# Constants drawn during the first loads, statistics moved beside the value products, and the last feed-forward products in another order

**Trace summary.** The page is one execution under the profiler, slowest core; times in us unless marked ns, Lnnn a source line. Parts: engine busy times, 40 slices in busy tenths (PEclk is TensorE's granted clock), DMA queues, the critical chain, the costliest instruction groups (busy, mean ns, idle before and its releaser), DMA issues. The chain is left out here.

```text
span 3039.3 us, 59817 instructions
## 1 busy us (share of the span) xinstructions
PE 2845.2 (94%) x23360; PEld 1975.3 (65%) x23360; DVE 2449.3 (81%) x4170; ACT 1569.4 (52%) x3741; POOL 1245.5 (41%) x1411
## 2 busy tenths in 40 slices
PE   6999999997899999999999999997799999999997
PEld 4777777775455555555555555554688888888886
DVE  6888888886788888888888888885687888888875
ACT  6777777776344444444444444443244343443433
POOL 2443444343355555555555555554022221222222
PEclk9999999999899999999999999998899999999999
DMA  3111111111000011011011000003988787887881
GB/s 105 38 49 52 40 49 47 50 38 38 25 25 29 30 34 34 25 34 34 31 34 34 31 28 26 27 27 90 257 186 198 173 200 180 190 196 173 201 188 46
DMA packets 94871, 250.20 MB, mean 82 GB/s; under 512 B 10240, under 2 KB 55936, under 8 KB 78208
## 3 DMA queue, kind: packets, MB, share of 16 engines
q1 hardware_dynamic: 94592, 246.39, 32.0%
HBM read 210.70 MB, written 35.65 MB: 81 GB/s over the span
## 5 line engine op out<-in xcount | busy, mean ns | idle before, releaser
L130 PE MATMUL b_shared<-expert_weights,b_srcT 128*128 128x512 f16 (+1 forms) x4032 | 904.9, 376 | 51.8 <-DVE b_mixed L1031 38.4
L130 PEld LDWEIGHTS b_shared<-expert_weights,b_srcT 128*128 128x128 f16 x4032 | 379.1, 98 | 498.1 <-DVE b_mixed L1031 64.4
L130 PE MATMUL c_acc<-output_weights,expert_weights 128*128 128x256 f16 x4096 | 683.4, 274 | 0.0
L130 PE MATMUL c_acc<-c_output_low,expert_weights 128*128 128x256 f16 x2048 | 561.6, 274 | 21.5 <-DVE expert_weights L1594 21.5
L1690 ACT CAST expert_weights<-c_gated 128x1024 f16<-128x1024 f32 x256 | 259.1, 1012 | 538.7 <-DVE c_gated L1587 317.9
L872 POOL TENSOR_TENSOR b_partial<-b_mixed 128x512 f32<-128x512 f32 x256 | 369.3, 1443 | 246.6 <-DVE b_mixed L1031 231.7
L328 POOL TENSOR_SCALAR a_probs<-a_probs,a_inv_sum 128x256 f32<-128x256 f32 x512 | 258.1, 522 | 437.6 <-DVE a_inv_sum L380 437.6
L130 PEld LDWEIGHTS c_acc<-output_weights,expert_weights 128*128 128x128 f16 x4096 | 403.1, 98 | 50.4 <-issue 0.3
L1170 ACT ACTIVATE b_probs<-b_pair,b_neg_max 128x256 f32<-128x256 f32 x512 | 238.7, 474 | 378.0 <-DVE b_neg_max L1038 378.0
L1594 DVE TENSOR_TENSOR expert_weights<-c_gated,expert_weights 128x1024 f16<-128x1024 f32 x256 | 312.2, 1220 | 101.8 <-ACT expert_weights L1690 97.3
L1587 DVE TENSOR_TENSOR c_gated<-expert_weights,c_headsT 128x1024 f32<-128x1024 f32 x256 | 323.0, 1262 | 58.0 <-DMA expert_weights<-gateT_scratch 42.5
(11 more groups left out here) (135 smaller groups left out, 4776.1 us busy)
## 6 DMA issues: line engine op xcount, KB each, us to landing
expert_weights<-gateT_scratch SPq DMA_DIRECT2D x256, 512.0 KB, 11.6
headsT_scratch<-b_headsT SPq DMA_DIRECT2D x64, 256.0 KB, 2.4
c_headsT<-headsT_scratch SPq DMA_DIRECT2D x32, 512.0 KB, 11.5
a_raw_next<-in_b_weights SPq DMA_DIRECT2D x16, 656.0 KB, 4.1
b_raw_next<-in_c_wo SPq DMA_DIRECT2D x16, 512.0 KB, 4.2
a_x_in<-in_x SPq DMA_DIRECT2D x16, 256.0 KB, 4.4
a_ctx_raw<-in_ctxT SPq DMA_DIRECT2D x16, 256.0 KB, 4.6
a_mask<-in_mask SPq DMA_DIRECT2D x16, 256.0 KB, 2.7
```

The costliest lines, as they stand in the source:

```text
L130: mm = nc.tensor.matmul(out, lhs(a), rhs(b), start=(first and n == 0), stop=(last and n == len(PASSES) - 1))
```

**Timings so far.**

| | before |
|---|---|
| median of 3 runs | 3043.28 us |
| profiled execution | 3041.05 us |
| its span in the trace | 3039.3 us |
| TensorE busy | 2845.2 us (94%) |
| VectorE busy | 2449.3 us (81%) |
| ScalarE busy | 1569.4 us (52%) |
| GpSimd busy | 1245.5 us (41%) |
| TensorE's granted clock, share of full | 0.984 |

**Task.**

```python
# x, ctx: (16, 256, 256); mask: (16, 1, 256, 256); 16 heads of 64
def xattn(q, k, v, mask):                      # Wq, Wk, Wv, Wo
    qh, kh, vh = heads(q @ Wq.T), heads(k @ Wk.T), heads(v @ Wv.T)
    probs = softmax(qh @ kh.T + mask)
    return merge(probs @ vh) @ Wo.T

def layer(src):                                # 8 experts, top 2, for values and outputs
    src = src + moe_attn(src)                  # q, k with rope; gated values; gated output
    src = ln(src) * ln1_g + ln1_b
    src = src + relu(src @ W1 + b1) @ W2 + b2  # 256 -> 1024 -> 256
    return ln(src) * ln2_g + ln2_b

x = x + tanh(g_xattn) * xattn(layernorm(x), ctx, ctx, mask)
x = x + tanh(g_ffn) * layer(layernorm(x))
```

**Patch.** The block ahead of the first stage goes. GpSimd draws the constants at the head of the first stage, the gates are loaded behind the weights, and ScalarE bends them in step 5. In the first stage the value products of the next image move from steps 2, 4, 6, 7 to steps 2, 3, 5, 6, its transposition from step 3 to step 4; the moments and the normalisation move from steps 0 and 1, one image ahead, to steps 5 and 6, two images ahead; the weight split moves from step 5 to step 3 and its rounding to step 1. In the third stage the down products of the second-last image leave the accumulation of the last one and are made after it, in two pieces around the last image's transposition; the last image's down products are made quarter by quarter of the hidden tile; VectorE's and GpSimd's order there follows, and GpSimd's loop over the images is unrolled.

```diff
             if i + 1 < B:
-                if j == 3:
+                if j == 4:
                     names.append(("xT", i + 1, 0))
-                elif j in (2, 4, 6, 7):
-                    names.append(("v", i + 1, (2, 4, 6, 7).index(j)))
+                elif j in (2, 3, 5, 6):
+                    names.append(("v", i + 1, (2, 3, 5, 6).index(j)))
...
+            sp.dma_start(t.gates_raw[:, 0:1], g_xattn.partition_broadcast(P)).then_inc(gates_loaded, 16)
+            sp.dma_start(t.gates_raw[:, 1:2], g_ffn.partition_broadcast(P)).then_inc(gates_loaded, 16)
             load_res(0)
             load_next(0)
+            sp.wait_ge(norm_done, 1)
+            settle(sp, t)
+            load_x(1)
             for i in range(B):
                 if i + 1 < B:
-                    sp.wait_ge(norm_done, i + 1)
-                    settle(sp, t)
-                    load_x(i + 1)
...
+                if i + 2 < B:
+                    sp.wait_ge(norm_done, i + 2)
+                    settle(sp, t)
+                    load_x(i + 2)
...
+            nc.gpsimd.memset(t.ident[:], 0.0).then_inc(ident_cleared, 1)
...
             for g in range(STEPS):
                 i, j = g // PAIRS, g % PAIRS
+                if g == 1:
+                    rstd_of(1)
                 if j == 1 and i + 1 < B:
-                    rstd_of(i + 1)
                     ctx_low(i + 1)
                 normalise_probs(g)
+                if j == 5 and i + 2 < B:
+                    rstd_of(i + 2)
...
-                    if j == 0 and i + 1 < B:
-                        moments_of(i + 1)
-                    if j == 1 and i + 1 < B:
-                        normalise(i + 1)
-                    if j == 5:
+                    if g == 0:
+                        moments_of(1)
+                    if g == 2:
+                        normalise(1)
+                    if j == 5 and i + 2 < B:
+                        moments_of(i + 2)
+                    if j == 6 and i + 2 < B:
+                        normalise(i + 2)
+                    if j == 3:
                         split_next(i)
...
-                    if j == 5:
+                    if j == 1:
                         round_next(i)
+                    if g == 5:
+                        bend_gates()
...
@@ third stage, every engine @@
-            for n in range(STEPS):
-                both(B, 0)(n)
-            for n in range(STEPS, 2 * STEPS):
-                ffn(B - 1, n, 1)
+            tail()
...
@@ third stage, GpSimd @@
-            with pool.Fori(0, B) as i:
-                chain.iteration(i)
-                rstd_of(0, 2 * i + 1, h1_rstd_done)
+            for i in range(B):
+                rstd_of(0, i, h1_rstd_done)
+                if i == B - 1:
+                    rstd_of(1, B - 2, z_rstd_done)
+                    pool.wait_ge(result_done, B - 1)
                 pool.wait_ge(norm1_done, i + 1)
...
-                rstd_of(1, 2 * i + 2, z_rstd_done)
+                if i != B - 2:
+                    rstd_of(1, i, z_rstd_done)
...
@@ third stage, VectorE @@
+            def tail():
+                for i, n in ((B - 1, RESIDUAL), (B - 1, NORM1), (B - 1, H1T_READ), (B - 2, Z), (B - 2, NORM2),
+                             (B - 1, Z), (B - 1, NORM2)):
+                    ffn(i, n, i % 2)
...
@@ third stage, TensorE @@
-                if n == DOWN:
+                if n == DOWN and i < B - 2:
...
+            def down(b, tiles):
+                for n in tiles:
+                    st, f = n // FC, n % FC
+                    mm = product(nc, shared[b][:, st * D:(st + 1) * D],
+                                 lambda a: hidden[:, a, f, st * P:(st + 1) * P], lambda a: w2[:, a, f, :],
+                                 f == 0, f == FC - 1)
+                return mm
+
+            def tail():
+                pe.wait_ge(hidden_done, FC // 2 * (B - 2) + FC // 2)
+                b = jobs.wait_free(pe, B - 2, "out")
+                down(b, range(0, ST * FC - 4))
+                ffn(B - 1, TURN, 1)
+                down(b, range(ST * FC - 4, ST * FC)).then_inc(jobs.done[b], 1)
+                for m in range(FC // 2):
+                    ffn(B - 1, UP + m, 1)
+                b = jobs.wait_free(pe, B - 1, "out")
+                nc.tensor.matmul(shared[b][:], zeros[:, 0:P], zeros[:], start=True, stop=False)
+                for m in range(FC // 2):
+                    pe.wait_ge(hidden_done, FC // 2 * (B - 1) + m + 1)
+                    for st in range(ST):
+                        for f in (2 * m, 2 * m + 1):
+                            mm = product(nc, shared[b][:, st * D:(st + 1) * D],
+                                         lambda a: hidden[:, a, f, st * P:(st + 1) * P], lambda a: w2[:, a, f, :],
+                                         False, st == ST - 1 and f == FC - 1)
+                mm.then_inc(jobs.done[b], 1)
```

More of the change, by code:

```diff
@@ L85, in wait_read @@
         eng.wait_ge(self.free[bank], use + 2)
[L88 to L104, removed]
 def scope(nc, ctx, tag):
@@ L149, in low_part, with phase_cross_attention @@
     return nc.vector.scalar_tensor_tensor(out=dst, in0=src, scalar=scale, in1=high, op0=ALU.mult, op1=ALU.subtract)
-def phase_cross_attention(nc, t, x, ctxT, mask, x1_dram, w, next_source, next_split):
+def phase_cross_attention(nc, t, x, ctxT, mask, g_xattn, g_ffn, x1_dram, w, next_source, next_split):
     with ExitStack() as ctx:
@@ L200, in phase_cross_attention @@
         jobs_high, zeroed = sem("jobs_high"), sem("zeroed")
+        gates_loaded, gates_bent, gates_done = sem("gates_loaded"), sem("gates_bent"), sem("gates_done")
+        ident_cleared, constants_done = sem("ident_cleared"), sem("constants_done")
         turned_high, heads_high = sem("turned_high"), sem("heads_high")
@@ L331, in normalise_probs @@
                 step.then_inc(probs_normed, 1)
+            nc.gpsimd.memset(t.ident[:], 0.0).then_inc(ident_cleared, 1)
+            for e in range(E):
+                nc.gpsimd.memset(t.order[:, e:e + 1], float(E - e))
+            nc.gpsimd.memset(t.minus_half[:], -0.5)
+            pool.wait_ge(ident_cleared, 1)
+            nc.gpsimd.affine_select(out=t.ident[:], in_=t.ident[:], compare_op=ALU.not_equal, fill=1.0, base=0,
+                                    pattern=[[-1, P]], channel_multiplier=1).then_inc(constants_done, 1)
+            pool.wait_ge(constants_done, 1)
             rstd_of(0)
@@ L405, in add_residual @@
                 dve.wait_ge(summed, i + 1)
+                dve.wait_ge(gates_done, 1)
                 dve.wait_ge(res_loaded, 16 * i + 16)
@@ L492, in round_next, with bend_gates @@
                 nc.scalar.activation(next_split[:, HI, i, :], raw_next[:], ACT.Copy, scale=WS).then_inc(next_high, 1)
+            def bend_gates():
+                act.wait_ge(gates_loaded, 32)
+                nc.scalar.activation(t.gates[:, 0:2], t.gates_raw[:], ACT.Tanh).then_inc(gates_bent, 1)
+                act.wait_ge(gates_bent, 1)
+                nc.scalar.activation(t.gates[:, 2:3], t.gates[:, 0:1], ACT.Copy, scale=1 / WS).then_inc(gates_done, 1)
             ctx_high_part(0)
@@ L620, in project_out @@
                     mm.then_inc(summed, 1)
+            pe.wait_ge(constants_done, 1)
             turn_x(0)
@@ L645, with setup @@
     pass
-def setup(nc, ctx, g_xattn, g_ffn):
+def setup(nc, ctx):
     t = Shared()
@@ L655, in setup @@
     t.order = ctx.enter_context(nc.sbuf_tensor("order", [P, E], F32))
[L656 to L683, removed]
+    t.gates_raw = ctx.enter_context(nc.sbuf_tensor("gates_raw", [P, 2], F32))
     return t
@@ L1418, in phase_output_ffn @@
         z_done, x1_based, rows_scaled, zeroed = sem("z_done"), sem("x1_based"), sem("rows_scaled"), sem("zeroed")
-        pool_chain = sem("pool_chain")
+        rstd_ready = sem("rstd_ready")
         residual_done, norm1_done, result_done, stored = (
@@ L1430, in phase_output_ffn, with statistics, every @@
         RESIDUAL, NORM1, H1T_READ, RELU, Z, NORM2 = 3, 5, 8, 12, STEPS + 3, STEPS + 5
-        def every(eng, project, ffn, weights):
+        def statistics(kind, i):
+            if (kind, i) in ((0, B - 1), (1, B - 2)):
+                return 2 * B - 2 + kind
+            return 2 * i + 1 + kind
+        def every(eng, project, ffn, weights, tail):
             def both(i, par):
@@ L1540, in _, with rstd_of @@
         def _(pool):
-            chain = Chain(pool_chain, 0, 2)
+            links = itertools.count(1)
             nc.gpsimd.memset(zeros[:], 0.0).then_inc(zeroed, 1)
[L1544 to L1549, removed]
+            def rstd_of(kind, i, done):
+                pool.wait_ge(stats_done, statistics(kind, i))
+                nc.gpsimd.tensor_scalar(rstd[:, kind], moments[:, kind, :, 1], EPS, None, ALU.add).then_inc(rstd_ready, 1)
+                pool.wait_ge(rstd_ready, next(links))
                 nc.gpsimd.tensor_tensor(rstd[:, kind], rstd[:, kind], t.minus_half[:, 0:ST], ALU.pow).then_inc(done, 1)
@@ L1626, in ffn @@
```

(39 more changed lines are left out.)

**Estimate beforehand.** The prediction saw TensorE working almost without a pause in the first stage, apart from waits for VectorE. Gains of 4.6 + 8 + 4 = 16.6 us took 3043.28 us to 3027 us; range 3012 to 3036 us.

**After the run.** New time over old: 0.9969, so close to no change.

The changed kernel takes 3030.76 us (median of 6 runs, 3029.65 to 3039.81) against 3041.99 us for the kernel before (median of 6, 3039.28 to 3044.26). The medians differ by 11.2 us. The ratio is 0.9969, with a 95% interval of 0.9956 to 0.9982, which is 5.5 to 13.4 us. The forecast was 3027 us, 16.6 us less than the 3043.28 us known at that time.

What follows compares the result with a forecast made beforehand.

Steps and rivals of the forecast that it cites:

- three gains: Whole kernel: 4.6 us at the start, 8 us in the first stage, 4 us at the end, 16.6 us in all.
- The start: Kernel's start: without the block ahead, the first load of x and TensorE's first work come earlier, 4.6 us gained.
- The first stage: First stage: VectorE's extra jobs move into steps with a value product, saving 0.5 us per image, 8 us over sixteen.
- waits of about 1.9 us per image: First stage: TensorE's waits for VectorE, 14.3 us (split heads) and 8.8 us (turned probabilities), spread over about twelve images.
- The end: Third stage's end: second-last image's down products run under the last normalisation; down products end near 3028, not 3032.4: 4 us.
- second-last result: Kernel's end: this result comes later than before, near 3014 us, delaying its store and the reload of x.
- The stretch from there to GpSimd's addition: Kernel's end: the second-last result's store and the reload of x take 5.48 us; the four subtractions queue behind the addition.
- a quarter of 5.41 us: Kernel's end: only a quarter of the last image's 5.41 us of down products still follows the last subtraction.
- the 3028 us of the forecast: Kernel's end: time near which the last down products would end, instead of 3032.4 us; 4 us gained, not 9.

**Why the forecast was right, and where it was not.**

The kernel became 11.2 us faster (3041.99 to 3030.76 us), where 16.6 us were forecast; the time is 3.8 us above the forecast and inside the range given (3012 to 3036 us). The main cause is the two ends of the kernel: in the traces the earlier start is worth about 4 us and the new order of the last feed-forward products about 3 us. With the new start alone, in the kernel before, the ratio was 0.9978; the median was 6.3 us lower (2.7 to 10.3 by the interval), and the last store came 3.3 us earlier in the trace. With the new start and the first-stage moves but the old third stage it was 0.9977, so the moves added nothing, and its end part took 3.3 us longer than the changed kernel's.

That the time lies well inside the range is in part luck. One of the three gains, 8 us, did not come. The two that came make about 7 us in the traces, which alone would give some 3035 us, near the edge of the range; about 3 us more, which no step of the forecast covers, brought the time to 3030.76 us.

**The start: right.** It was forecast that dropping the block that drew the constants first saves the 4.6 us by which it held up the load of x. TensorE's first work came 4.7 us earlier, its first scores 3.8 to 4.8 us earlier in the traces of the kernels with the new start, and 4.8 us were left at the end of the first stage with this part alone. At the last store it was 3.3 us.

**The first stage: the step that failed.** It was forecast that the waits of about 1.9 us per image would shrink by 0.5 us, because the statistics, the normalisation and the weight split go into steps with a value product; 8 us in all. In the middle of the stage the spacing of the images grew instead, from 44.39 to 44.62 us. Two things were wrong.

- The 1.9 us were the sum of a window divided by its images. In a middle image it was 1.24 us (0.87 and 0.37 us); the rest lay in the stage's last images (8.6 us of waits between 700 and 760 us). There was less to be had than the sum showed.
- An extra job of VectorE stands last in its step, so it delays the step that follows. What counts is whether TensorE has a value product in that next step, ahead of the product that VectorE is late for. The forecast saw that two of the jobs precede a step without one, and still counted a gain. The split (1.51 us) ahead of step 4 now costs 0.55 us and the normalisation (0.82 us) ahead of step 7 costs 0.60 us. When these two jobs alone were put into steps that a value product follows, the waits fell from 1.31 to 0.70 us per image, the spacing to 44.07 us, and the stage ended 6.6 us earlier than in the changed kernel. A wait of 0.31 us for the split heads stayed in one of those steps, because the product that needs them stands ahead of the value product there.

What the steady loss of 3.1 us took away over thirteen images the first and the last two images gave back: the stage's last store came at 745.0 us with the moves and 744.7 us without, both with the new start.

**The end: right in its mechanism, 4 us forecast and 2.7 to 3.3 measured.** It was foreseen that the second-last result would come later and that its store and the reload of x would hold up GpSimd's queue. That is shown: GpSimd stood 3.64 us for the reload, with the four subtractions, two relus and all down products behind it. With GpSimd's addition moved behind the subtractions, the stretch between the last two stores went from 20.35 to 13.33 us. Each engine works through a stream of its own and synchronizes with the others only through semaphores, says the Trainium skill (Trainium Architecture — The Big Picture, Inside one NeuronCore); the trace agrees, in that GpSimd's stream stops at one wait while the subtractions behind it, whose inputs are ready at 3005.24 us and 3006.63 us (end of the roundings), begin at 3011.74 us.

The forecast put the second-last result near 3014 us in the times of the kernel before; it came at 3005.62 us, which with the 8.14 us already gained at the 14th image's store is 3013.76 us. The stretch from there to GpSimd's addition, forecast at 5.48 us, took 4.90 us, and the addition with the four subtractions took 6.57 us, where the rows before (1.26 us, and 1.15 us each) make 5.86 us; the two differences nearly cancel. The term that was mis-sized is the last one, a quarter of 5.41 us for the down products after the last subtraction, so 1.35 us. They ended at 3021.64 us (3014.28 and 7.36), 4.55 us after the last subtraction (3017.09 us). With 4.55 us in the place of 1.35 us the forecast's terms add up to 3029.9 us, against 3029.8 us measured (3021.64 and 8.14); with 1.35 us they give 3026.7 us, so the 3028 us of the forecast held over a microsecond that its terms do not show. TensorE had stood 6.24 us before them, and its granted clock fell. Windows of the changed kernel: stretch, length, busy time of PE, PEld, DVE, ACT and POOL, granted clock, DMA share and GB/s:

```profile
3002.20:3008.00 5.80, 5.40 (x48) 4.62 (x48) 2.69 (x8) 2.81 (x6) 2.30 (x3) 1.00 0.13 45
3008.00:3014.00 6.00, 0.12 (x1) 0.13 (x2) 0.00 (x0) 0.98 (x3) 3.48 (x3) 0.79 0.15 44
3014.00:3022.00 8.00, 7.64 (x49) 5.54 (x48) 0.24 (x1) 1.83 (x4) 2.31 (x3) 0.73 0.01 2
```

With GpSimd's addition moved, the wait was 1.3 us, the granted clock stayed at 1.00 and the same 48 products took 5.40 us; they then ended 2.40 us after the last subtraction. So of the 3.2 us by which the term of 1.35 us was too small, about 2 us go with the clock, and the rest is there at the full clock too. The Trainium skill (TensorE: Matmul & The Clock Gate, What's actually happening) gives the clock two states, 1.2 and 2.4 GHz, the lower after idleness; the means of 0.73 to 1.00 in these windows fit a mixture of the two.

The clock also has a share in the gain at the end, which the forecast did not count. In the kernel before, TensorE stood 4.91 us and then 1.40 us ahead of the last image's 48 up products, which took 8.21 us at a granted clock of 0.65:

```profile
3015.90:3024.10 8.20, 8.20 (x48) 6.06 (x48) 0.00 (x0) 4.14 (x9) 3.57 (x3) 0.65 0.12 32
```

In the changed kernel the second-last image's down products fill that gap, and the up products took 5.40 us. The last image's up and down products together took 13.62 us before (13.74 and 13.75 us in the two other runs with the old third stage), 12.76 us in the changed kernel and 10.80 us with the addition moved. Between the traces before and after, the new order removed one loss to the clock, about 2.8 us, and met another, about 2 us.

**What no part of the forecast covers.** About 3 us of the shift arise where nothing was expected. From the last store of the first stage to the second image's store of the source rows in the second one, a stretch in which the code of all these kernels is the same, it took 79.54 us before and 77.94 us after, but 79.42 us in the run with GpSimd's addition moved, which has the same code there as the changed kernel, and 79.60 us with the new start alone. The granted clock differs likewise: from 780 to 800 us it was 0.83 in the changed kernel and 0.74 with the addition moved. So much as these 1.6 us differs between runs of the same code, and they can't be booked to the change. From the 15th store of the source rows in the second stage to the 14th image's result in the third, the three kernels with the old order took 1063.2 to 1065.0 us and the three with the new one 1061.9 to 1062.9 us; whether the unrolled loop of GpSimd brings that microsecond stays open.

**What to carry to other kernels.**

An extra job on a helping engine was paid here in the step after it: place it ahead of a step in which the engine that sets the pace has other work first, and judge a move by the spacing of one image in steady state, not by waits summed over a stage. In an engine that works through its operations in a fixed order, as GpSimd does here, an operation that waits for a store and a reload belongs behind the work that does not need it; here that one statement was worth 7 us, more than the whole reordering of the tail. Work removed from the start was mostly kept: of the 4.7 us by which TensorE began earlier, 4.8 us showed at the end of the first stage and 3.3 us at the last store, in the trace with that part alone. And a wait of TensorE can cost twice, as in the 48 products that took 7.36 us behind one of 6.24 us and 5.40 us behind one of 1.3 us.

**What the runs showed of the hardware.**

The granted clock in the first image differs between runs of the same code. From 24 to 36 us it was 0.86 in the changed kernel and 1.00 in the run with the old third stage, and from 36 to 48 us 1.00 and 0.86, though the first stage of the two is the same; the kernel before had 0.96 and 0.76. Windows of the kernel before and then of the changed kernel, from 36 to 48 us:

```profile
36.00:48.00 12.00, 9.52 (x59) 5.10 (x58) 8.05 (x21) 5.72 (x14) 3.14 (x7) 0.76 0.01 2
```

```profile
36.00:48.00 12.00, 10.78 (x93) 6.99 (x95) 8.70 (x22) 6.76 (x19) 3.67 (x8) 1.00 0.08 23
```

So part of the 2.3 us that the changed kernel gained inside its first image (from 4.08 to 6.35 us) may be the clock's, and a difference of one or two microseconds between two profiled executions is not read as an effect of an edit.

The path from a store over the reload to the addition took 4.90 us in the changed kernel (3005.62 to 3010.52 us), and 2.23 us of it passed before the reload was issued, which the code makes wait for the store's end. That the last step of a transfer confirms its write, which can be long for a target in device memory, stands in the Trainium skill (Perfetto Trace Analysis, DMA Instruction — HWDGE (DVE, Sync)); the trace does not contradict it: it shows 2.23 us for the store with its confirmation, and not how much of that the confirmation took.
